# Q's and K's three bf16 parts stored once each, the six places put together by attention's loads, and the bias on VectorE

**Profile.** The page is one execution under the profiler, slowest core; times in us unless marked ns, Lnnn a source line. Parts: engine busy times, 40 slices in busy tenths (PEclk is TensorE's granted clock), DMA queues, the critical chain, the costliest instruction groups (busy, mean ns, idle before and its releaser), DMA issues. The chain is left out here.

```text
span 4604.4 us, 90789 instructions
## 1 busy us (share of the span) xinstructions
PE 3890.9 (85%) x29059; PEld 1966.1 (43%) x29060; DVE 3232.9 (70%) x7580; ACT 2955.7 (64%) x6013; POOL 2372.5 (52%) x2953
## 2 busy tenths in 40 slices
PE   7489999899677777779879999996988698897897
PEld 4144444463222222226423333335974244443796
DVE  3388888547799999994459999982126688886113
ACT  7388888767666666666758888883324366675332
POOL 3166666310599888980321544444545235555452
PEclk9699999999899999999979999998989799998998
DMA  7633333103300100000263333324665534442666
GB/s 248 181 86 86 88 88 85 33 0 138 131 30 29 42 31 29 29 15 0 100 199 87 90 91 91 91 73 152 212 202 184 160 103 110 109 109 78 199 212 198
DMA packets 500316, 485.90 MB, mean 106 GB/s; under 512 B 160194, under 2 KB 434755, under 8 KB 499808
## 3 DMA queue, kind: packets, MB, share of 16 engines
q1 hardware_dynamic: 481744, 443.29, 32.2%
q0 software_dynamic: 18160, 37.42, 2.3%
HBM read 321.07 MB, written 159.42 MB: 104 GB/s over the span
## 5 line engine op out<-in xcount | busy, mean ns | idle before, releaser
L1623 ACT ACTIVATE p_probs<-p_t_ps 128x512 f32<-128x512 f32 (+1 forms) x2048 | 1030.3, 558 | 364.7 <-PE p_t_ps L1394 176.4
L1413 PE MATMUL p_o_ps<-p_probs,p_v_st 128*32 128x256 f32 (+3 forms) x8704 | 723.7, 406 | 1.4 <-ACT p_probs L1608 1.0
L1719 DVE TENSOR_REDUCE p_row_max<-p_s_ps 128x1 f32<-128x512 f32 x1024 | 632.9, 678 | 56.0 <-PE p_s_ps L1343 56.0
L2420 POOL TENSOR_TENSOR p_dbx<-p_dtx,p_b_sb 128x512 f32<-128x512 f32 x512 | 635.4, 1271 | 42.8 <-DVE p_state L2469 40.1
L1343 PE MATMUL p_s_ps<-p_s_k,p_s_q 48*128 48x512 bf16 (+3 forms) x3072 | 613.2, 335 | 48.1 <-DVE p_row_max L1716 25.9
L1376 PE MATMUL p_t_ps<-p_t_q,p_t_k 50*128 50x512 bf16 (+3 forms) x3072 | 546.4, 334 | 112.7 <-ACT p_probs L1623 47.3
L2469 DVE TENSOR_TENSOR_SCAN p_state<-p_da,p_dbx 128x1024 f32<-128x1024 f32 x256 | 584.5, 2283 | 20.9 <-ACT p_da L2334 20.5
L1716 DVE CUSTOM_DVE_ANT_0 p_tried<-p_s_ps,p_s_bias 128x512 bf16<-128x512 f32 (+3 forms) x1024 | 440.4, 481 | 126.7 <-PE p_s_ps L1343 124.4
L1716 DVE CUSTOM_DVE_ANT_0 p_tried<-p_s_ps,c_mask_row 128x512 bf16<-128x512 f32 (+3 forms) x1024 | 442.9, 486 | 104.8 <-PE p_s_ps L1343 99.0
L1279 POOL TENSOR_TENSOR p_probs<-p_probs,xn 128x384 f32<-128x384 f32 (+1 forms) x384 | 408.9, 1093 | 161.5 <-ACT p_probs L1621 161.3
L2242 PE MATMUL p_y_ps<-p_prod,c_ident 128*128 128x512 f32 x1024 | 484.5, 595 | 3.4 <-DVE p_gated L2486 3.4
(11 more groups left out here) (308 smaller groups left out, 7203.4 us busy)
## 6 DMA issues: line engine op xcount, KB each, us to landing
p_wb<-in_w SPq DMA_DIRECT2D x142, 512.0 KB, 3.5
p_s_q<-stack_q SPq DMA_DIRECT2D x384, 96.0 KB, 2.3
p_s_k<-stack_k SPq DMA_DIRECT2D x384, 96.0 KB, 2.4
p_t_q<-stack_q SPq DMA_DIRECT2D x384, 96.0 KB
p_t_k<-stack_k SPq DMA_DIRECT2D x384, 96.0 KB
mamba_inputs<-p_out SPq DMA_DIRECT2D x16, 1536.0 KB, 5.6
p_raw<-routed_rows SPq DMA_DIRECT2D x142, 130.0 KB, 3.2
stack_q<-p_parts SPq DMA_DIRECT2D x48, 384.0 KB, 2.6
```

The source lines that it names most:

```text
L1413: mm = pe.matmul(o_ps[32 * j:32 * j + 32, at:to], v_st[:, g % 2, c, j, :], probs[:, g % 2, j, place[c] + at - first:place[c] + to - first] ...
L1623: act.activation(exps, tile, ACT.Exp, scale=scale).then_inc(expd, 1)
L1719: read = dve.tensor_reduce(found, scores, X, ALU.max)
L2420: pool.tensor_tensor(dbx[:, n % R, half(h)], dtx[:, u, h], b_sb[:, n % RB], ALU.mult).then_inc(dbx_ready, 1)
```

**Timings so far.**

| | before |
|---|---|
| time, median of 3 | 4601.64 us (4599.99 to 4606.18) |
| profiled execution | 4606.52 us, span 4604.4 us |
| busy share of the span | PE 85%, DVE 70%, ACT 64%, POOL 52% |
| loads of `s_q`, `s_k`, `t_q`, `t_k` | 384 each, 96 KB each |
| layer 0's projection, 100 to 110 us | DMA share 1.01, 346 GB/s; ACT busy 8.49 us of 10 |
| SyncE's first loads of two groups in a row | 500.17 and 510.35 us (layer 0), 2703.34 and 2714.16 us (latent), 3911.12 and 3920.45 us (rotary) |

**Task.**

```python
q = (x @ WQ.T + bQ).reshape(b, t, 16, 8).transpose(0, 2, 1, 3)   # k and v alike
scores = jnp.einsum('bhqd,bhkd->bhqk', q, k) / jnp.sqrt(8.0)
...  # layer 0: + rel_bias, causal; layer 1 a: latent = x @ Wl + bl, k and v from latent, not causal
...  # layer 1 b: no bias on q and k, rotary embedding of q and k, causal
attn = jax.nn.softmax(scores, axis=-1)
out = jnp.einsum('bhqk,bhkd->bhqd', attn, v).transpose(0, 2, 1, 3).reshape(b, t, d) @ WO.T + bO

x = x + attn_a0(norm(x)); x = x + recurrent_ffn(norm(x)); x = x + mamba(norm(x)); x = x + recurrent_ffn(norm(x))
x = x + attn_a1(norm(x)); x = x + expert_ffn(norm(x)); x = x + attn_b1(norm(x)); x = x + expert_ffn(norm(x))
```

**Modification.**

`project` stores each of Q's and K's three parts once, [block, part, 128 features, 512 tokens], the values first, then each part once it is made: six stores of 128 KB and one of 256 KB a block instead of six that hold 12 places and one of 256 KB. `attend` puts the six places together with its loads: for each of Q and K, each half of the partitions and each of the three steps one load of 24, 16 or 8 rows of 2 KB, where one load of 48 rows of two times 1 KB did it before. So a group has 12 loads for `s_q` and `s_k` where it had 4, and 12 for `t_q` and `t_k` where it had 4. The features are permuted in the weights on the host, so that the two pairs of heads lie side by side. In the layer 0 and latent projections VectorE makes `whole`, product plus bias, instead of ScalarE.

```diff
@@ -828,10 +828,9 @@
                                   ).then_inc(added, 1)
 
 
-Q_PARTS = (0, 0, 0, 1, 1, 2)
-K_PARTS = (0, 1, 2, 0, 1, 0)
+PARTS = 3
 STEPS = ((0, 3), (3, 2), (5, 1))
-PLACES = len(Q_PARTS)
+PLACES = sum(count for _, count in STEPS)
 ROWS = PLACES * DK
 SHIFT_ROWS = 2
 MASKED = -1e30
...
@@ -923,14 +922,6 @@
                     act.wait_ge(v_mm, n - 1)
                 act.activation(xs[:, n % 2], lat_ps[0:C, :], ACT.Identity, bias=w["bl"]).then_inc(lat_read, 1)
 
-            def whole_of(n):
-                for s, bias in enumerate(("bq", "bk")):
-                    act.wait_ge(side_mm, 2 * n + s + 1)
-                    if n >= 2:
-                        act.wait_ge(rest_ready, 2 * (n - 2) + s + 1)
-                    act.activation(whole[:, s, n % 2], side_ps[:, s, 0], ACT.Identity, bias=w[bias]
-                                   ).then_inc(side_read, 1)
-
             def high_of(n):
                 buffer_stored(act, n)
                 for s in range(2):
...
@@ -957,8 +948,6 @@
                     latent_of(n)
                 if n >= 1:
                     middle_of(n - 1)
-                if not rotary:
-                    whole_of(n)
                 high_of(n)
                 if n + 2 < NB:
                     norm.deviation(act, n + 2)
...
@@ -973,6 +962,15 @@
                 dve.tensor_tensor(by_cos[:, s], w["cos"], side_ps[:, s, 0], ALU.mult).then_inc(side_read, 1)
                 dve.tensor_tensor(by_sin[:, s], w["sin"], side_ps[:, s, 1], ALU.mult).then_inc(side_read, 1)
 
+            def whole_of(n):
+                for s, bias in enumerate(("bq", "bk")):
+                    dve.wait_ge(side_mm, 2 * n + s + 1)
+                    if n >= 2:
+                        dve.wait_ge(rest_ready, 2 * (n - 2) + s + 1)
+                        dve.wait_ge(high_ready, 2 * (n - 2) + s + 1)
+                    dve.tensor_scalar(whole[:, s, n % 2], side_ps[:, s, 0], w[bias], None, ALU.add
+                                      ).then_inc(side_read, 1)
+
             def rest_of(n, s):
                 dve.wait_ge(high_ready, 2 * n + s + 1)
                 if n >= 2:
...
@@ -993,6 +991,8 @@
 
             scaled(0)
             scaled(1)
+            if not rotary:
+                whole_of(0)
             for n in range(NB):
                 for s in range(2):
                     if rotary:
...
@@ -1005,6 +1005,8 @@
                         rest_of(n, s)
                 if n + 2 < NB:
                     scaled(n + 2)
+                if not rotary and n + 1 < NB:
+                    whole_of(n + 1)
             for s in range(2):
                 if rotary:
                     rest_of(NB - 1, s)
...
@@ -1032,21 +1034,23 @@
 
         @block.sync
         def _(sp):
-            def store(n, u):
-                for first, count in STEPS:
-                    for s in range(2):
-                        dst = stacks[s][n, :, first:first + count]
-                        src = (parts[:, Q_PARTS[first], 0, u].unsqueeze(1).to_broadcast([P, count, T]) if s == 0
-                               else parts[:, 0:count, 1, u])
-                        sp.dma_start(dst, src).then_inc(stored[u], 16)
+            def store_v(n, u):
                 sp.dma_start(v_dram[n].rearrange("p c g d -> p (c g d)"), v_sb[:, u].rearrange("p c d -> p (c d)")
                              ).then_inc(stored[u], 16)
 
+            def store_part(n, u, part):
+                for s in range(2):
+                    sp.dma_start(stacks[s][n, part], parts[:, part, s, u]).then_inc(stored[u], 16)
+
             for n in range(NB):
                 sp.wait_ge(v_ready, n + 1)
+                store_v(n, n % PB)
+                sp.wait_ge(high_ready, 2 * n + 2)
+                store_part(n, n % PB, 0)
                 sp.wait_ge(middle_ready, 2 * n + 2)
+                store_part(n, n % PB, 1)
                 sp.wait_ge(low_ready, 2 * n + 2)
-                store(n, n % PB)
+                store_part(n, n % PB, 2)
             for u in range(PB):
                 sp.wait_ge(stored[u], 16 * STORES * ((NB - 1 - u) // PB + 1))
 
...
@@ -1084,6 +1088,8 @@
     UNROLL = 1 if USES_OF_GROUP % RING == 0 else RING
     FROM, TO = (3 if routed else UNROLL), NB - 1
     GROUPS = 4 * NB
+    S_LOADS = 16 * 2 * 2 * len(STEPS)
+    T_LOADS = S_LOADS + 16 * 2
     HALF = P // 2
     BY_DVE, BY_POOL, LATE = set(), set(), None
     EXP_ORDER = list(itertools.product(range(2), range(NTILE)))
...
@@ -1176,23 +1182,30 @@
 
         @block.sync
         def _(sp):
-            def heads_of(src, bb, g, r):
-                return src[ds(bb, 1), 4 * DK * g:4 * DK * (g + 1)
-                           ].rearrange("a (q r d) i t -> r (a d i) q t", q=2, r=2)[r]
+            def heads_of(s, part, to, bb, g, r):
+                at = 4 * DK * g + 2 * DK * r
+                return stacks[s][ds(bb, 1), part:to, at:at + 2 * DK].rearrange("a i (d q) t -> (a i) d (q t)", q=2)
+
+            def load_heads(q, k, bb, g, loaded):
+                for r in range(2):
+                    for part, (first, count) in enumerate(STEPS):
+                        at = HALF * r + DK * first
+                        sp.dma_start(q[at:at + DK * count, g % 2].rearrange("p q t -> p (q t)"),
+                                     heads_of(0, part, part + 1, bb, g, r).to_broadcast([count, DK, 2 * T])
+                                     ).then_inc(loaded, 16)
+                for r in range(2):
+                    for first, count in STEPS:
+                        at = HALF * r + DK * first
+                        sp.dma_start(k[at:at + DK * count, g % 2].rearrange("p q t -> p (q t)"),
+                                     heads_of(1, 0, count, bb, g, r)).then_inc(loaded, 16)
 
             def load_s(b, k):
                 bb, g = spread(b, k)
-                for dst, src in ((s_q, stacks[0]), (s_k, stacks[1])):
-                    for r in range(2):
-                        sp.dma_start(dst[HALF * r:HALF * r + ROWS, g % 2], heads_of(src, bb, g, r)
-                                     ).then_inc(s_loaded[g % 2], 16)
+                load_heads(s_q, s_k, bb, g, s_loaded[g % 2])
 
             def load_t(no, b, k):
                 bb, g = spread(b, k)
-                for dst, src in ((t_q, stacks[0]), (t_k, stacks[1])):
-                    for r in range(2):
-                        sp.dma_start(dst[HALF * r:HALF * r + ROWS, g % 2], heads_of(src, bb, g, r)
-                                     ).then_inc(t_loaded[g % 2], 16)
+                load_heads(t_q, t_k, bb, g, t_loaded[g % 2])
                 store_m(no, b, k)
                 sp.wait_ge(m_stored[g % 2], 16 * (2 * bb + g // 2) + 16)
                 for r in range(2):
...
@@ -2532,7 +2545,8 @@
             loads.append((small[name].ap(), a[name]))
         ident = sb("c_ident", [P, P])
         load_x(core, a["x"], x, (ident, a["ident"]), loads)
-        stacks = [nc.dram_tensor(f"stack_{s}", [NB, P, PLACES, T], BF16).ap() for s in "qk"]
+        stacks = [nc.dram_tensor(f"stack_{s}", [NB, count, P, T], BF16).ap()
+                  for s, count in (("q", PARTS), ("k", PARTS))]
         shift_dram = nc.dram_tensor("shifts", [NB, HEADS, 4, SHIFT_ROWS, P], BF16).ap()
         v_dram = nc.dram_tensor("values", [NB, P, 4, 4, 32], F32).ap()
         masks = {name: small[name][:, :, :] for name in ("ident16", "mask_t")}
...
@@ -2629,10 +2643,11 @@
                 dve.memset(zero[:, :], 0.0).then_inc(made, 1)
             if turn is not None:
                 dst, src = turn
-                d = dst[:, :, :].rearrange("p s (c two) -> p s c two", two=2)
-                s = src[:, 0:2, :].rearrange("p s (c two) -> p s c two", two=2)
-                dve.tensor_scalar(d[:, :, :, 0], s[:, :, :, 1], -1.0, None, ALU.mult).then_inc(made, 1)
-                dve.tensor_copy(d[:, :, :, 1], s[:, :, :, 0]).then_inc(made, 1)
+                for k in range(2):
+                    d = dst[:, k].rearrange("p (c two q) -> p c two q", two=2, q=2)
+                    s = src[:, k].rearrange("p (c two q) -> p c two q", two=2, q=2)
+                    dve.tensor_scalar(d[:, :, 0], s[:, :, 1], -1.0, None, ALU.mult).then_inc(made, 1)
+                    dve.tensor_copy(d[:, :, 1], s[:, :, 0]).then_inc(made, 1)
 
 
 def lay_out(inputs):
...
+    side = np.arange(P).reshape(4, 2, 2, DK).transpose(0, 2, 3, 1).reshape(P)
-    o["l0_w"] = c(np.stack([f["L0_attn_a_" + n].T for n in ("WQ", "WK", "WV")] + [f["L0_attn_a_WO"].T[lies]], 1))
+    o["l0_w"] = c(np.stack([f["L0_attn_a_" + n].T[:, side] for n in ("WQ", "WK")] + [f["L0_attn_a_WV"].T,
+                                                                              f["L0_attn_a_WO"].T[lies]], 1))
+    o["l0_b"] = c(np.stack([f["L0_attn_a_bQ"][side], f["L0_attn_a_bK"][side], f["L0_attn_a_bO"]], 1))
+    o["mla_w"] = c(np.stack([f["L1_attn_a_Wq"][:, side], f["L1_attn_a_Wo"][lies]], 1))
```

(28 more changed lines are left out.)

**Effect.** Change in run time: +36.4%.

| | before | after |
|---|---|---|
| time, median | 4605.64 us (8 runs) | 6276.92 us (8 runs) |
| ratio after/before | | 1.3636, 95% interval 1.3621 to 1.3651 |
| profiled span | 4604.4 us | 6286.9 us |
| layer 0's attention, first `s_q` load to last transposed score | 187.8 to 869.3: 681.5 us | 168.4 to 1416.4: 1248.0 us |
| latent attention, the same | 2360.1 to 3108.5: 748.4 us | 2900.1 to 4159.9: 1259.8 us |

The kernel is 36% slower, 1671 us, and the whole of it lies in the three attentions: 566.5 + 511.4 + 638.1 = 1716.0 us more, while everything outside them gives back 33.5 us. That is the 1682.5 us between the two spans. The three attentions do unequal work and took unequal times before; now all three take 1248 to 1260 us, and from one store of the shift to the next the median is 19.3 us in each, where it was 10.2, 11.3 and 9.4 us. One thing paces them all.

The account below looks back on a forecast made before the run. It took ScalarE to pace the latent projection, full DMA engines layer 0's, and SyncE's issue to be the price in attention. 40 us saved against 109 us added gave 69 us more: 4670 us, range 4575 to 4860.

Parts of the forecast that it names:

- 0.31 us with its gap: SyncE, attention loads: estimated price of one new piece, between 0.27 us (4 KB) and 0.45 us (96 KB); 24 take 7.4 us.
- Its second way out: All three attentions: if a piece costs near 0.40 us, they run at SyncE's pace and the kernel takes over 4900 us.
- this wait at 1.7 us a group: Last attention, SyncE's loop: the wait for the shift's own store stays, 1.7 us.
- absorb about 2 us a group: Last attention: SyncE's waits for VectorE's shift and TensorE's scores could hide about 2 us of extra issue a group.
- nearly safe at 24 and 8 us: Late shift rows cost layer 0's attention about 24 us (0.4 us a group) and the latent one about 8 us.
- 9.3 us a group: Last attention: a group grows from some 9.3 us to 10.5, 77 us over 64 groups.
- 18 + 18 + 4: Gains in us: latent projection 18, layer 0's projection 18, rotary projection's shorter last store about 4; 40 in all.
- the latent term: Latent projection: ScalarE sets the pace; VectorE taking two bias evictions saves some 1.1 us a block, 18 us a stage.

**Why the prediction was wrong: the price of an issue on SyncE.**

The prediction was 4670 us, from 4575 to 4860, and the kernel took 6277. It named the right place and the right direction; two terms of its sum were far too small, a third was missing, and one of the gains was not there. A group below is one of the 64 groups of four heads of an attention, and a piece is one of the small loads that put the six places together.

- **The main cause: SyncE issues 24 loads a group where it issued 8, and 16 of the 24 cost it more than the large loads did.** The prediction put an issue at 0.31 us with its gap, between a 4 KB load at 0.27 us and a 96 KB load at 0.45 us, so 7.4 us for 24. The 24 took 15.1 us of a group of 19.1 us. The step that failed is this reading between two sizes: the price does not fall with the bytes there. With every load of the kernel before cut in three, all else left, an issue of 32 KB took 0.46 us with its gap, as one of 96 KB had, and the kernel took 5526.8 us, 926 us more. Even the pieces of 16 KB took 0.43 us in the changed kernel. The greater number, with some slow issues that come with it in that kernel, thus makes over half of the loss.
- **The shape of the pieces.** A source of 3 x 8 or 2 x 8 rows that fills 24 or 16 rows costs more than a plain run. In the changed kernel 16 of 24 pieces have that shape, and their median issue took 0.71 and 0.62 us where the plain 8-row piece took 0.43. Two kernels with sixteen loads a group, equal in number, bytes and packets of data, took 4843.7 us with plain rows and 5563.8 us with 6 x 8 rows for 48; the median issue went from 0.42 to 0.70 us. The number of DMA engines, which differs too, does not explain it: with all pieces on eight engines the plain one took 0.46 us and the others 0.65 and 0.67. The prediction had no term for the shape. Its second way out, 0.40 us a piece and over 4900 us, was nearer, but was not given the weight. Why SyncE needs longer for such a source is not shown.
- **The landing of the shift's store.** The prediction kept this wait at 1.7 us a group; in the changed kernel it is 2.6 us in the rotary attention. From the issue of the store to SyncE's next issue it is 2.91 us in the mean of all groups. With the rows of a piece ordered feature by feature, so that the pieces run on 8 DMA engines and no longer on 3, 2 or 8 (the packet counts at the end of this section bear this out), that distance was 1.50 us and the kernel took 6083.9 us, 193 us less than the changed one, while an issue stayed as dear. From 600 to 900 us the store landed in 2.9 us in the changed kernel and in 1.4 us there. That it waits behind packets of the pieces is the likely reason; only the effect of the order is shown.
- **What could hide it.** The prediction let SyncE absorb about 2 us a group in the rotary attention, its waits for VectorE and TensorE. These waits did vanish: 0.1 us a group is left. But with 11 us more of issue a group, not 3.7, hiding 2 is of no weight, and the other two attentions, which it had counted as nearly safe at 24 and 8 us, lost 566 and 511 us: a queue that is just under its limit in one stage is not far from it in the next. They went from 10.2 and 11.3 us a group to 19.3 in both. Its sum also has a slip: 9.3 us a group, 3.7 more and 2 of them absorbed, make 11.0 us and not 10.5, which is 32 us over the 64 groups and changes nothing against 1671.
- **The projections.** It put 40 us of gain on them, 18 + 18 + 4. Layer 0's gave 19.4 us up to its attention's first load; the latent and the rotary one gave 7.5 and 6.7 us between their first value block and that load. The sum, 33.6, is near; the latent term is not: from its first value block to its last that stage took 85.7 us before and after, and what it gave lies behind the last block, the shorter last store. The step that failed there is which engine sets the pace. ScalarE looked like it, but TensorE was busy for the whole stretch before and after. The windows of the latent projection (PE, PEld, DVE, ACT and POOL busy us, PEclk, DMA share, GB/s), before and after:

```profile
2270.00:2330.00 60.00, 60.00 (x186) 25.19 (x186) 26.39 (x41) 58.08 (x103) 23.68 (x21) 1.00 0.90 313
```

```profile
2820.00:2880.00 60.00, 60.00 (x183) 24.75 (x182) 41.43 (x61) 48.92 (x83) 22.68 (x20) 1.00 0.51 181
```

  ScalarE fell from 58.08 to 48.92 us of 60 and a block still takes 5.9 us: 60.00 of 60 us is TensorE's, at full granted clock. In layer 0's projection TensorE was busy 36.39 of 40 us, and that stage did shorten, from 77.0 to 63.8 us between its first and last value block.

The account, from kernel to kernel. The kernel before took 4601 us. With each load cut in three, 24 plain issues a group instead of 8, it took 926 us more. The changed kernel with its pieces ordered feature by feature took 557 us more than that. The changed kernel itself, with its pieces on few engines, took another 193. That is 6277. From the kernel cut in three to the changed one, 750 us, the traces give the parts: the median prices of the shapes make 753 us more over all issues, the slow single issues 178 us less, the slower landing of the store 214 us more, and the projections some 34 us less, 755 in all. Why the kernels with many plain issues have the slow single ones no run here shows.

TensorE's granted clock fell from a mean of 0.948 to 0.808. That is a consequence and not the cause: in the attentions it was 0.98 before and 0.68 to 0.76 after, where TensorE waits 6 to 8 us in every group for the shift rows, and SyncE, which sets the pace, waits for TensorE only 3.6 to 9.1 us in 600.

The Trainium skill, in "DMA: Bandwidth & Descriptors", section "Why a DMA increments its semaphore by 16 and not by 1", states that a transfer issued from SyncE uses the largest number of engines up to 16 that divides the slowest dimension larger than 1 of both sides, and that each of these engines writes the semaphore once. The trace agrees. By that rule the pieces of 24, 16 and 8 rows run on 3, 2 and 8 engines; with the other transfers of a group that makes 140 packets of 4 bytes a group, and 228 with every piece on 8 engines. Counted in the trace from 600 to 900 us there were 2169 in the changed kernel, 139 a group of 19.2 us, and 3740 with the rows feature by feature, 226 a group of 18.1 us; over the whole traces the two differ by 16896, which is just 88 for each of the 192 groups. The Trainium skill, on the same page under "Rules for kernel authors", warns of a leading zero-stride broadcast, which is what Q's pieces of 24 and 16 rows are; K's have the same leading 3 or 2 without being a broadcast. Both together cost 193 us here; the larger costs were of another kind, the price on the issuing engine.

**What to carry to other kernels.**

Before a load is cut in pieces, add up the issuing engine's own line in the timeline: the number of issues times what a back-to-back issue takes there, plus the round trips it waits for, against the period of the loop. Price a new piece at the plain back-to-back issue of the same queue, 0.42 to 0.46 us here from 16 to 96 KB, and at 0.62 to 0.71 us if the source counts its rows in two dimensions where the destination has one; smaller loads buy nothing where the issue is the limit. And before work is moved off the engine that looks busiest, check that no other is busy for the whole stretch too.

**What the runs showed of the hardware that was not expected.**

- A back-to-back issue on SyncE's queue took 0.42 to 0.43 us (0.46 with the gap) for 96, 48 and 32 KB alike, over 16 engines, and 0.43 us for plain pieces of 16 KB over 8. The loads of 4 KB at 0.27 us are the exception here; what makes them cheap no run here separates.
- With 6 x 8 source rows for 48 destination rows the same issue took 0.70 us. In the changed kernel 3 x 8 rows took 0.71, 2 x 8 rows 0.62 and the plain 8 rows 0.43 us.
- More dimensions alone are not dearer: the loads of the kernel before have 48 rows of two 1 KB runs on both sides and cost 0.43 us.
- About half as many engines (4.3 a piece against 8) slow the landing of what stands behind: from the issue of a store of 8 KB to the next issue that waits for it 2.91 us against 1.50 in the mean of 192 groups. They do not make the issue dearer (3.76 against 3.82 us for six).
